# Two attentions and a mixture of experts: second attention started inside the first, loads reordered, scatter index kept in the row, scales moved to VectorE

## What was changed

Five things change. The slots -6 to -2 of the second attention are placed after slots 60 to 64 of the first, on every engine, and the matmuls that kept PE busy in the slots below 0 are gone. The gains and offsets of the first layer norm come by four small loads of their own, the 1 MB of all rows after the tokens, and the product of two weights is formed after the first eight slots of the pipeline and not ahead of it. The token number is written as an integer, and the final scatter reads it in the row, so the copy is gone; there are seven buffers of rows and not six, and a buffer is loaded again when the scatter that reads it has landed. The scale of the first layer norm (`ln_apply`) and the sum of the residual (`result_rows`) are done by DVE and not by POOL. Two PSUM banks swap their roles.

```diff
-NOWHERE = float(1 << 20)
+NOWHERE = 1 << 20
-        NR = 6
+        NR = 7
-        ids = [sb(f"ids{i}", [P, 1], U32) for i in range(2)]
-        def pipeline(eng, slot, first=1):
+        def pipeline(eng, slot, early, weights=None, first=1):
             for i in range(-1, first):
                 for j in range(UN):
                     slot(i, j)
+                if i == -1 and weights is not None:
+                    weights()
 ...
             for i in range(ITER - 2, ITER + 1):
                 for j in range(UN):
                     slot(i, j)
+                    n = UN * (i - ITER) + j + GB
+                    if 0 <= n < len(EARLY):
+                        early(EARLY[n])
-        bS, bPT, bU, bO, bQ, bK, bX = bk[0:2], bk[2], bk[3], bk[4], bk[5], bk[6], bk[7]
+        bS, bPT, bU, bX, bQ, bK, bO = bk[0:2], bk[2], bk[3], bk[4], bk[5], bk[6], bk[7]
+        EARLY = range(-6, -1)
         def ffn_pipeline(slot):
-            for s in range(-6, TILES + 5):
+            for s in range(EARLY[-1] + 1, TILES + 5):
                 slot(s, s // 2)
 # SyncE
             load_kv(0, 0)
+            for dst, h, r in ((lng, 0, R_GX), (lnb, 0, R_BX), (lng, 1, R_GL), (lnb, 1, R_BL)):
+                sp.dma_start(dst[64 * h:64 * h + 64, :],
+                             rows[r * D:(r + 1) * D].partition_broadcast(64)).then_inc(ln_rows, 16)
+            sp.dma_start(pw[:], proj_w).then_inc(weights_in, 16)
             load_kv(1, 1)
-            sp.dma_start(rowb[:], rows.partition_broadcast(P)).then_inc(rows_in, 16)
-            sp.dma_start(pw[:], proj_w).then_inc(weights_in, 16)
-            sp.dma_start(xo[:], xo_w).then_inc(weights_in, 16)
+            sp.dma_start(xo[:], xo_w).then_inc(xo_in, 16)
             load_kv(2, 0)
             load_kv(3, 1)
             sp.dma_start(x1[:], x_tiles).then_inc(x_in, 16)
+            sp.dma_start(rowb[:], rows.partition_broadcast(P)).then_inc(rows_in, 16)
 ...
             def load_rows(n, r, row=None):
-                wait(sp, m_y, n - NR + 1)
-                wait(sp, m_ids, n - NR + 1)
+                if n >= NR:
+                    sp.wait_ge(out_sent[(n - NR) % 2], 16 * ((n - NR) // 2 + 1))
 # POOL
-            def ln_apply(g, par):
-                pool.wait_ge(sc_ready, g + 1)
- ...
-                if jj == 0 and valid(g + 2, GROUPS):
-                    ln_apply(g + 2, j // GB)
-            pipeline(pool, slot)
+            def early(s):
+                if s == EARLY[0]:
+                    pool.wait_ge(rows_in, 16)
+                    pool.wait_ge(z_ready, GROUPS)
+                    pool.wait_ge(x1_done, 2)
+                slot2(s, s // 2)
+            pipeline(pool, slot, early)
 ...
-            def result_rows(n, q, r):
-                pool.wait_ge(hr_in[r], 16 * (n // NR + 1))
-                wait(pool, out_sent[q], 16 * (n // 2))
-                pool.tensor_copy(ids[q][:], hr[r][:, 2 * D:ROW]).then_inc(m_ids, 1)
-                pool.wait_ge(m_yb, n + 1)
-                pool.tensor_tensor(ys[q], yb[q], hr[r][:, D:2 * D], ALU.add).then_inc(m_y, 1)
             for n in range(BLOCKS):
-                result_rows(n, n % 2, n % NR)
                 pool.wait_ge(m_y, n + 1)
-                pool.wait_ge(m_ids, n + 1)
                 pool.indirect_dma_start(
-                    out, bass.IndirectOffsetOnAxis(ids[n % 2][:, 0:1], 0), ys[n % 2], None,
+                    out, bass.IndirectOffsetOnAxis(hr[n % NR].bitcast(U32)[:, 2 * D:ROW], 0), ys[n % 2], None,
                     bounds_check=N - 1, oob_is_err=False,
                 ).then_inc(out_sent[n % 2], 16)
 # DVE, first attention
+            def ln_apply(g, par):
+                dve.wait_ge(sc_ready, g + 1)
+                wait(dve, kvT_psum, g - 1)
+                wait(dve, kvu_ready, g - 1)
+                for b in range(GB):
+                    last = dve.tensor_scalar(group(kvn[par], b), group(kvraw[par], b), mv[par][:, 2 * b:2 * b + 1],
+                                             sc[par][:, b:b + 1], ALU.subtract, ALU.mult)
+                last.then_inc(z_ready, 1)
 ...
                 if j % 2 == 1 and valid(t_of(i, j, 3), TILES):
                     residual(t_of(i, j, 3))
+                if jj == 1 and valid(g + 2, GROUPS):
+                    ln_apply(g + 2, par)
 # DVE, between the attentions
+            def early(s):
+                if s == EARLY[0]:
+                    dve.wait_ge(ffn_in, 32)
+                    dve.wait_ge(x1_done, 6)
+                    dve.wait_ge(z_ready, GROUPS)
+                    dve.wait_ge(qkl_psum, 4 * GROUPS)
+                    dve.wait_ge(kxr_psum, 2 * GROUPS)
+                slot2(s, s // 2)
+            pipeline(dve, slot, early)
+            dve.wait_ge(x1_done, TILES)
+            dve.wait_ge(rows_in, 16)
             ffn_pipeline(slot2)
 # DVE, experts
+            def result_rows(n, q, r):
+                dve.wait_ge(m_yb, n + 1)
+                wait(dve, out_sent[q], 16 * (n // 2))
+                dve.tensor_tensor(ys[q], yb[q], hr[r][:, D:2 * D], ALU.add).then_inc(m_y, 1)
 ...
+                if valid(n - 1, BLOCKS):
+                    result_rows(n - 1, 1 - q, (n - 1) % NR)
 # PE
             def slot2(s, g):
                 even = s % 2 == 0
-                if s < 0:
-                    keep_warm(0, F)
-                    keep_warm(1, F)
 ...
+            def early(s):
+                if s == EARLY[0]:
+                    pe.wait_ge(ffn_in, 32)
+                    pe.wait_ge(kvT_ready, GROUPS)
+                    pe.wait_ge(qkl_done, 4 * GROUPS)
+                slot2(s, s // 2)
+            pipeline(pe, slot, early, weights)
+            pe.wait_ge(x1_done, TILES)
 ...
             ffn_pipeline(slot2)
```

More of the change, by code:

```diff
@@ L224, in build @@
         weights_in = sem("weights_in")
+        xo_in = sem("xo_in")
         ffn_in = sem("ffn_in")
@@ L360, in build @@
         m_y = sem("m_y")
-        m_ids = sem("m_ids")
         out_sent = [sem(f"out_sent{i}") for i in range(2)]
-        bS, bPT, bU, bO, bQ, bK, bX = bk[0:2], bk[2], bk[3], bk[4], bk[5], bk[6], bk[7]
+        bS, bPT, bU, bX, bQ, bK, bO = bk[0:2], bk[2], bk[3], bk[4], bk[5], bk[6], bk[7]
+        EARLY = range(-6, -1)
         def t_of(i, j, lag):
@@ L468, in _ @@
             pool.wait_ge(fill_set, 1)
-            pool.memset(fillb[:, 2 * D:ROW], NOWHERE).then_inc(fill_set, 1)
-            tokf = pay.rearrange("p (t w) -> p t w", w=ROW)[:, :, 2 * D]
+            pool.memset(fillb.bitcast(U32)[:, 2 * D:ROW], NOWHERE).then_inc(fill_set, 1)
+            tokf = pay.bitcast(U32).rearrange("p (t w) -> p t w", w=ROW)[:, :, 2 * D]
             pool.iota(tokf, pattern=[[P, TILES]], base=0, channel_multiplier=1,
                       allow_small_or_imprecise_dtypes=True).then_inc(tok_set, 1)
[L473 to L477, removed]
             pool.wait_ge(consts_in, 16)
             pool.wait_ge(ones_set, 1)
-            pool.wait_ge(ln_rows, 4)
+            pool.wait_ge(ln_rows, 64)
             def ln_scale(g, par):
@@ L654, in _, with weights @@
         def _(act):
[L655 to L659, removed]
+            def weights():
+                act.wait_ge(wvT_ready, 1)
+                act.activation(wvT[:], bS[0][:], ACT.Copy).then_inc(wvT_copied, 1)
+                for h in range(2):
+                    act.wait_ge(wvo_ready, h + 1)
+                    act.activation(wvo[:, h * 512:(h + 1) * 512], bk[1 + h][:], ACT.Copy).then_inc(wvo_copied, 1)
             act.wait_ge(zeros_set, 6)
@@ L718, in slot @@
                     kvT_copy(g + 2, j // GB)
-            pipeline(act, slot)
-            act.wait_ge(ffn_in, 32)
             def hnT_copy(g, par):
@@ L790, in slot2 @@
                     hnT_copy(g + 2, g % 2)
+            def early(s):
+                if s == EARLY[0]:
+                    act.wait_ge(ffn_in, 32)
+                    act.wait_ge(qkl_psum, 4 * GROUPS)
+                    act.wait_ge(kxr_psum, 2 * GROUPS)
+                slot2(s, s // 2)
+            pipeline(act, slot, early, weights)
             ffn_pipeline(slot2)
@@ L1139, in _, with weights @@
             pe.wait_ge(consts_in, 16)
[L1140 to L1146, removed]
-                for p in range(PAIRS):
[L1148 to L1151, removed]
+            def weights():
+                pe.wait_ge(xo_in, 16)
+                for p in range(PAIRS):
+                    last = pe.transpose(bS[0][:, p * P:(p + 1) * P], wv[:, p * P:(p + 1) * P], ident)
+                last.then_inc(wvT_ready, 1)
+                pe.wait_ge(wvT_copied, 1)
+                for h in range(2):
+                    for p in range(PAIRS):
+                        last = pe.matmul(bk[1 + h][:, p * D:(p + 1) * D],
+                                         wvT[64 * h:64 * h + 64, p * P:(p + 1) * P],
+                                         xo[64 * h:64 * h + 64, p * D:(p + 1) * D], start=True, stop=True)
+                    last.then_inc(wvo_ready, 1)
+                pe.wait_ge(wvo_copied, 2)
```

(18 more changed lines are left out.)

## What the kernel has to compute

```python
# 64 sequences of 64 tokens, width 128, all float32
x = x + xattn(ctx, layernorm(x))      # 8 heads of 64; keys and values from ctx and from layernorm(x)
x = x + ffn(layernorm(x))

def xattn(x, latents):                # both 64 rows; attention of latents over 128 rows
    xn, ln = layer_norm(x, gx, bx), layer_norm(latents, gl, bl)
    q = ln @ Wq
    k = concat(rope(xn @ Wk), ln @ Wk); v = concat(xn @ Wv, ln @ Wv)
    return softmax(q k^T / 8) v @ Wo

def ffn(x):                           # 16 heads of 8, then 8 experts of width 512
    hn = layer_norm(x); x = x + attention(hn) @ wo + bo
    hn2 = layer_norm(x); idx = argmax(hn2 @ gate_w + gate_b)   # one expert per token
    return x + (relu(hn2 @ w1[idx] + b1[idx]) @ w2[idx] + b2[idx])
```

## The kernel as it stood

| stretch, us | what | PE busy | DVE | ACT | POOL |
|---|---|---|---|---|---|
| 100 to 200 | first attention, steady | 90.57 | 63.33 | 66.07 | 72.05 |
| 200 to 290 | first attention, steady | 83.63 | 58.88 | 61.72 | 62.16 |
| 330 to 340 | its last slots | 7.16 | 0.65 | 4.36 | 2.08 |
| 340 to 350 | second attention's slots below 0 | 9.14 | 3.91 | 1.40 | 7.17 |
| 400 to 460 | second attention, steady | 56.58 | 48.80 | 39.52 | 43.20 |
| 600 to 671 | experts | 49.81 | 29.58 | 27.77 | 41.87 |

### One profiled run, no edit

The page is one execution under the profiler, slowest core; times in us unless marked ns, Lnnn a source line. Parts: engine busy times, 40 slices in busy tenths (PEclk is TensorE's granted clock), DMA queues, the critical chain, the costliest instruction groups (busy, mean ns, idle before and its releaser), DMA issues.

```text
span 671.1 us, 17581 instructions
## 1 busy us (share of the span) xinstructions
PE 580.0 (86%) x5605; PEld 456.1 (68%) x5605; DVE 407.7 (61%) x1084; ACT 382.0 (57%) x1113; POOL 442.4 (66%) x600
## 2 busy tenths in 40 slices
PE   2689999999999999999789999899899959988890
PEld 2467777777777777778545676676666745888780
DVE  1465667656655666556225888788888653555450
ACT  1256676666666776667515766567676522555450
POOL 5667666777676667773255667679896573666663
PEclk9989999999999999999998999799999678999996
DMA  4402456655444558990000000000001012222220
GB/s 173 172 17 78 200 158 165 165 165 154 125 123 116 140 165 237 276 251 1 1 0 2 2 2 2 1 26 18 28 24 34 26 70 90 81 84 77 75 68 8
DMA packets 46340, 60.44 MB, mean 90 GB/s; under 512 B 2612, under 2 KB 41783, under 8 KB 45760
## 3 DMA queue, kind: packets, MB, share of 16 engines
q1 hardware_dynamic: 43488, 53.26, 27.5%
q0 software_dynamic: 2784, 6.32, 2.7%
HBM read 18.26 MB, written 41.77 MB: 89 GB/s over the span
## 4 chain that ended last, share of the span: by engine, by line
PE 49%; DVE 14%; POOL 14%; issue 11%; DMA 7%; ACT 1%; POOLq 0%; DVEq 0%; SPq 0%; ACTq 0%
PE bank L1164 9%; DMA out<-qbd_all,ids 6%; DVE rs L865 6%; POOL kvn L498 6%; PE bank L1223 6%; PE bank L1214 5%; PE bank L1204 4%; PE bank L1316 4%; PE bank L1302 4%; PE bank L1292 4%; PE bank L1346 3%; PE bank L1195 3%; POOL out L646 2%; POOL pr L524 2%; POOL qbd_all L640 1%
## 5 line engine op out<-in xcount | busy, mean ns | idle before, releaser
L524 POOL TENSOR_TENSOR pr<-pr,rsum 128x512 f32<-128x512 f32 x64 | 66.7, 1043 | 63.4 <-DVE rsum L873 63.4
L1164 PE MATMUL bank<-kvT,pw 128*128 128x256 f32 x384 | 102.9, 394 | 2.1 <-ACT qbd_all L675 1.4
L667 ACT ACTIVATE pr<-bank,nmax 128x128 f32<-128x128 f32 x256 | 91.5, 390 | 3.1 <-DVE nmax L850 3.1
L865 DVE TENSOR_TENSOR rs<-bank,cst 32x512 f32<-32x512 f32 x128 | 87.9, 687 | 2.3
L850 DVE TENSOR_REDUCE nmax<-bank 128x4 f32<-128x512 f32 x64 | 41.2, 686 | 75.8 <-PE bank L1195 75.8
L686 ACT ACTIVATE prT<-bank 128x512 f32<-128x512 f32 x64 | 38.2, 597 | 75.4 <-PE bank L1204 75.4
L1164 PEld LDWEIGHTS bank<-kvT,pw 128*128 128x128 f32 x384 | 70.9, 198 | 11.5 <-ACT qbd_all L675 2.5
L1214 PE MATMUL bank<-prT,kvu 128*128 128x256 f32 x256 | 71.8, 403 | 3.5 <-ACT prT L686 3.5
L1223 PEld LDWEIGHTS bank<-wvo,uT 128*128 128x128 f32 x512 | 59.6, 191 | 11.9 <-ACT uT L695 11.9
L1223 PE MATMUL bank<-wvo,uT 128*128 128x128 f32 x512 | 65.7, 281 | 2.2 <-ACT uT L695 2.2
L498 POOL TENSOR_SCALAR kvn<-kvraw,mv,sc 128x128 f32<-128x128 f32 x64 | 50.1, 797 | 24.5 <-DVE kvu L845 24.2
(11 more groups left out here) (141 smaller groups left out, 1318.5 us busy)
## 6 DMA issues: line engine op xcount, KB each, us to landing
sorted_rows<-fillb SPq DMA_DIRECT2D x14, 2441.5 KB, 11.8
kvraw<-kv_rows SPq DMA_DIRECT2D x16, 256.0 KB, 2.9
qbd_all<-sorted_rows SPq DMA_DIRECT2D x27, 128.5 KB, 2.1
x<-x_tiles SPq DMA_DIRECT2D x1, 2048.0 KB, 8.0
w1s<-moe_w SPq DMA_DIRECT2D x1, 2048.0 KB, 7.7
w2s<-moe_w SPq DMA_DIRECT2D x1, 2048.0 KB, 13.2
kk_all<-sorted_rows SPq DMA_DIRECT2D x12, 128.5 KB, 2.1
rowb<-rows SPq DMA_DIRECT2D x1, 1024.0 KB, 7.1
```

The costliest lines, as they stand in the source:

```text
L524: pool.tensor_tensor(pv, pv, rsum[q][:, 0:PAIRS].rearrange("p (a k) -> p a k", k=1) .to_broadcast([P, PAIRS, P]), ALU.mult).then_inc(p_nor ...
L667: last = act.activation(pr[q][:, p * P:(p + 1) * P], bS[q][:, p * P:(p + 1) * P], ACT.Exp, bias=nmax[q][:, p:p + 1], accum_out=esum[q][:, ...
L865: last = dve.tensor_tensor(blocks(rs)[to], blocks(bK)[frm], cst[frm, C_SIN:C_SIN + S].rearrange("p (b k) -> p b k", b=1).to_broadcast([32, ...
L1164: last = pe.matmul(out[:, a * GB * S:(a + 1) * GB * S], w[:, p * P:(p + 1) * P], kv.rearrange("p (b k) -> p b k", b=GB)[:, :, first:first ...
```

## Expected

PE was taken as the bound in the first attention, POOL back to back in the experts; gains of 15 + 5 + 8 + 11 = 39 us led from 671.55 to about 632 us, between 618 and 650 us.

## On the chip

The kernel now needs 7.2% less time.

The changed kernel takes 625.03 us (median, 620.87 to 625.73) beside 671.59 us, a ratio of 0.928 (95% interval 0.922 to 0.934): 46.6 us less. The profiled execution took 624.97 us, span 623.1 us, with a mean granted clock of TensorE of 0.954.

What follows compares the result with a forecast made beforehand.

Steps and rivals of the forecast that it cites:

- First attention: First attention: moving the rows' scales from POOL to DVE ends PE's wait; 1.1 us from each of some 14 groups, 15 us.
- Start: Prologue: small loads and a faster scale gain about 7 us, the weights' product gives back some 2 us; net 5 us.
- Everything about 7 us earlier: Prologue: small loads and a faster scale let everything start about 7 us earlier, before the weights' product gives back some 2.
- Seam: Between the attentions: 13 us of pipeline filling moves into the drain, which lengthens by perhaps 5 us; net 8 us.
- Experts: Experts: without copy and sum POOL needs 1.8 us a block, PE takes over at about 2.1; 39 times 0.3, 11 us.
- The strongest way to be slower: Early slots stall the drain, 10 us at the seam; DVE delays row maxima 1.5 us a group; about 680 us; slower: 0.02.

## Review

### Why the prediction was right in direction and size, and where its steps missed

The kernel went from 671.59 to 625.03 us; 632 us were predicted, between 618 and 650. The main cause of the gain is that POOL, busy for 134 of 190 us in a steady stretch of the first attention, no longer holds up PE: with nothing but the rows' scales put back on POOL the kernel takes 644.96 us, 19.9 us more, and a group 19.11 us and not 17.47; in the traces its first attention ends 26.4 us later. Two further causes add to it: POOL's copy and sum in the experts (put back with all that belongs to them: 639.13 us, 14.1 us more) and the filling between the attentions (early slots put back behind the first attention: 633.7 us, 8.7 us more by the medians of four executions that span 626.6 to 637.6 us, and 10.4 us by the first row maximum of the second attention in the trace). The three medians add up to 42.7 of the 46.6 us, but each holds what the clock did in the second attention of its own executions, so this is no exact account. The start is 2.2 us earlier at group 0 in the first profile and 3.8 us in a second one; the new order of the loads was not run by itself.

Part of the nearness of 632 to 625.03 is luck: three gains were taken 17.0 us too small, and against them stood a start taken too high and a loss that nobody foresaw.

**First attention: 15 us predicted, 22.3 measured over 14 groups.** The mechanism was right: PE waited 1.53 us in every group for a normalisation that POOL did late because of 3.13 us of scales, and four DVE scales did fit into DVE's wait. The mis-sized term is the gain of a group, taken as 1.1 us, which is 10.1 less 9.0, the spacing of two outputs with and without the scale. The two halves of a group are not alike: the one of 9.0 us also holds four transposes of 0.60 us, so the other did not stop at 9.0 but went to 8.50. PE's own busy time had the number: 174.20 us of 190, times 19.12 us, is 17.5 us a group, and the kernel now runs at 17.47 with PE busy 170.00 of 170 us.

**Why order was not enough.** One might think that the scales only stood at the wrong place in POOL's queue. With them one place later, behind the normalisation, the group still took 18.89 us and the kernel 648.57 us: PE's wait of 1.53 us became one of 1.24 us at the next normalisation. Of the kernel's time a further part was lost at its start (group 0 at 43.91 us and not at 37.46). So at neither of the two places did POOL keep up; only without this load did PE run without a wait.

**Start: net 5 us predicted, 2.2 to 3.8 measured.** "Everything about 7 us earlier" held up to the first transposes (18.52 to 11.71 us) and no further. After them a load of ACT's function tables stood on the path: 1.28 us at 12.89, which began once the first transposes had ended; in the kernel before it began at 0.72 us, under the loads. The Trainium skill, page "ScalarE: Activation LUTs", section "What ACT_TABLE_LOAD costs", gives about 1283 ns for this load; the trace agrees with 1.28 us. The product of the weights then held the first scores until 29.98 us, as predicted. From the first transposes to the first scores it took 18.27 us and not 15.06. From there to group 0's copy the first profile took 7.48 us, with the clock at half for 3.4 us twice (from 29.9 and from 36.7 us), and the kernel before 6.09 us, as did the second profile, in which the clock fell only at 35.5 us. How much of the start belongs to the loads, the trace with the scales back on POOL shows: the first transposes come at 13.89 us there, so 4.6 of the 6.8 us are those of the loads and 2.2 those of the scales, and the first scores at 32.45 us, only 1.1 us earlier than in the kernel before.

**Seam: net 8 us predicted, 11.3 measured.** The 13 us of filling went (13.1). The drain grew by 1.8 us and not by the 5 us assumed for up to three insertions on POOL: most of that work fell where POOL was waiting anyway (for 3.87 us and 2.37 us ahead of two normalisations of the drain). With the early slots behind the first attention, the drain took 33.1 us as in the kernel before, and the first row maximum of the second attention came 10.4 us later.

**Experts: 11 us predicted, 17.4 measured.** POOL's back-to-back work did set the block, and PE took over, as predicted. The mis-sized term is again the gain of one block, taken as 0.3 us from a single wait of PE's weight load, which by its row ended with a load of rows and not with POOL. The blocks were 2.46 us apart on average, not 2.41, and are now 2.00 us apart (2.06 in a second profile) and not 2.1. Here too PE's own busy time had the number: 77.92 us in the 93.43 us of 38 blocks, so 2.05 us a block, and now 1.94. In the kernel before PE also waited 8.3 us in all for loads of rows in that stretch, and in the first profile of the changed kernel not at all; what the seventh buffer has in this was not run by itself. With the whole stretch put back as it was, the blocks are 2.49 us apart.

**Second attention: no change predicted, 4.7 us lost in the first profile.** This was not foreseen, and it is not the change's code. Row maxima keep their distance up to tile 12, and after that the granted clock decides: 30.7 us at half (1.2 GHz) in this profile, 20.5 in the kernel before. A second profile of the same instructions had 23.8 us at half and lost 0.6 us. Over seven profiles each us at half clock costs 0.42 us. The Trainium skill, page "TensorE: Matmul & The Clock Gate", section "What's actually happening", says that the clock is gated by how busy PE has been recently and has the two levels of 1.2 and 2.4 GHz; the traces agree, with 0.50 and 1.00 granted. What PE did before the two long falls is a pause for DVE's routing work, of 2.39 us ahead of the fall at 391.7 us and of 1.70 us ahead of the one at 439.4 us. With two matmuls of 512 columns in each of these pauses, and in a third, the clock stayed at 1.00 in both windows where it had been 0.66 and 0.55, the second attention took 171.7 us, and the kernel 617.36 us, 7.7 us less.

**The strongest way to be slower** had the early slots stall the drain and DVE hold up the row maxima by 1.5 us a group. DVE came close, and one term was mis-sized: the four scales took 2.71 us beside a busy POOL, where 1.3 us were reckoned, and ended at 129.10 us, as the row maxima started at 129.02 by the profile. The wait of 2.58 us was used up, and nothing was lost.

The sum, 39 us predicted beside 48.0 between the profiles, is too small by some 9 us: 7.3 from the groups, 6.4 from the experts and 3.3 from the seam were missed, the start was 2.8 too high, and 5.4 us were lost in the second attention and behind it.

### What to carry to other kernels

Where one engine's queue holds up a saturated one, the floor is the saturated engine's own busy time per period (here 17.5 of 19.1 us), not the length of a neighbouring slot, which may hold other work. Before moving work within the queue of the engine in the way, add up that queue: at 70% busy, the one later place that was tried only moved the wait. And before trusting a few us in a stretch that the change doesn't touch, compare the time at half clock and take a second profile; if a short pause stands before a fall, fill it.

### What the runs showed of the hardware

- After a pause of PE of 2.39 us the granted clock fell to 0.50, but not always, and for different times. At tile 12 of the second attention the same pause was followed by 6.8 us at half in the kernel before, by 10.2 us in the first profile of the changed kernel, and by no fall in the profile with the scales put back on POOL. At tile 20 a pause of 1.70 us was followed by 13.7 us at half in the first profile of the changed kernel, and one of 1.92 us by no fall in the kernel before; nor did any fall follow the waits of 1.5 to 1.6 us, one in each steady group of the first attention, in the kernel before. The cause of that choice was not tried.
- The same four DVE scales took 1.11 us with POOL idle (at 7.78 us) and 2.71 us with POOL at work on its own elements (at 126.39 us). POOL's normalisation kept its 1.04 us. Two of the four took 0.97 and 1.31 us and ended 0.08 us behind the two POOL operations beside them (127.28 and 128.50 us); the other two took 0.33 us each.
- In the kernel before, POOL stood 0.79 to 0.82 us between its sum and its indirect DMA of 1.00 to 1.02 us in 38 of 39 blocks, so the pair of copy and sum (0.64 us) was only a quarter of POOL's 2.41 us a block.
